# Whole-row expert loads, moved preparations, a half-wise spread and reordered steps in a two-layer transformer kernel

### Which function is being tuned?

```python
# second layer, attention, per chunk of 128 tokens (state S carried along)
scores = einsum('bhtd,bhsd,hts->bhts', qi, ki, mask)      # mask: decay, causal
o = scale * (einsum('bhts,bhsd->bhtd', scores, vi) + einsum('bhtd,ht,bhde->bhte', qi, lam_t, S))
S = lam_T * S + einsum('bhtd,ht,bhte->bhde', ki, lam_rev, vi)
out = rmsnorm(rmsnorm(o, norm_w), proj_norm_w) @ weight_quant(proj_w).T
...
# second layer, experts: G = 8 groups, each with the weights of its dominant expert
gu = gate_up_proj[dominant_experts]     # (8, 192, 256): 96 gate rows, then 96 up rows
dn = down_proj[dominant_experts]        # (8, 256, 96)
h = einsum('th,goh->tgo', x, gu)
gate, up = split(h, 2)
y = einsum('tgi,ghi->tgh', silu(gate) * up, dn)
out = einsum('tg,tgh->th', w_tg, y)     # w_tg: top 8 of 32 gate probabilities, summed by group
```

### Which lines change?

Six things change together. The gate-up rows of an expert come in one DMA of 64 partitions with three whole rows each, and not in two of single rows; the columns of the product are therefore read in another order. The experts' numbers are loaded before the loop. The clearing of `st_q` moves behind the token work on GpSimd, which keeps one token tile of four and not two; the decay masks are made in quarters; `E5` moves into the heads, and the down rows (`D`, now `WD`) into step 1. Queries and keys are spread in halves of 256 tokens: the second half is issued behind the first two stacks, and ScalarE's copies of `QA01` wait for both. In the steps `AT1` and `OT` come earlier, VectorE reads `OC` before ScalarE, and the last step begins with its scores, which get a buffer of their own.

```diff
-        AFTER_LAST = ["AV10", "O2", "O3", "TQ0", "TQ1", "H0", "H1", "O0", "O1", "TQ2", "TP", "FP", "E5", "GT", "D0", "D1", "D2"]
+        AFTER_LAST = ["AV10", "O2", "O3", "TQ0", "TQ1", "H0", "H1", "O0", "O1", "TQ2", "TP", "GT", "FP"]
...
-                names = [moe[0], moe[1], oc, st, kv, at0, late_[0], late_[1], moe[2], late_[2], late_[3], s0, s1, at1, moe[3],
-                         s2, s3, ot, dn, po]
+                names = [moe[0], moe[1], oc, st, kv, at0, at1, *down_, late_[0], late_[1], moe[2], ot, late_[2], late_[3], s0, s1,
+                         moe[3], s2, s3, dn, po]
             else:
-                names = [oc, st, kv, at0, s0, s1, s2, s3, at1, ot, f"OC_{r}", dn, po, f"OT_{r}", f"PO_{r}"]
+                names = [s0, s1, s2, s3, oc, st, kv, at0, at1, f"OC_{r}", ot, dn, po, f"OT_{r}", f"PO_{r}"]
...
+            sp.wait_ge(dom_in, 16)
+            experts = [sp.value_load(dom[0:1, g:g + 1], min_val=0, max_val=E - 1) for g in range(G)]
...
-            with sp.Fori(0, G // 2) as n:
-                for odd in range(2):
-                    e = sp.value_load(dom[0:1, bass.ds(2 * n + odd, 1)], min_val=0, max_val=E - 1)
...
-                    sp.dma_start(at[P - cut:P] if odd else at, first_rows).then_inc(gu_in, 16)
-                    sp.dma_start(after if odd else after[0:I2 - cut], last_rows).then_inc(gu_in, 16)
+            for g, e in enumerate(experts):
+                half_ = slice(64 * (g % 2), 64 * (g % 2) + 64)
+                sp.dma_start(raw_gu[half_, 3 * (g // 2):3 * (g // 2) + 3, :],
+                             gate_up[bass.ds(e, 1)].rearrange("a (p j) d -> p (a j) d", j=3)).then_inc(gu_in, 16)
...
-            def spread(c):
+            def spread(c, rest):
+                half_ = CH // 2
...
-                        sp.dma_start(dst, stag["hl".index(which)][:, 2 * part:2 * part + 2, :].bitcast(F32)).then_inc(qk_out, 16)
-                sp.wait_ge(qk_out, 96 * (c + 1))
+                        src = stag["hl".index(which)][:, 2 * part:2 * part + 2, rest * half_:(rest + 1) * half_].bitcast(F32)
+                        sp.dma_start(dst, src).then_inc((qk_out, qk_rest_out)[rest], 16)
...
-            spread(0)
+            spread(0, 0)
+            spread_done(0, 0)
             stack(0)
             stack(1)
-            spread(1)
+            spread(0, 1)
+            spread_done(0, 1)
+            spread(1, 0)
+            spread(1, 1)
             stack(2)
+            spread_done(1, 0)
+            spread_done(1, 1)
...
-            pool.wait_ge(g_ready, last_round.ready("AV10"))
-            for n_ in range(2):
-                nc.gpsimd.memset(st_q[n_][:].bitcast(F32), 0.0).then_inc(stacks_zero, 1)
-
...
-                for t in range(4 * c + 2, 4 * c + 4):
+                for t in range(4 * c + 3, 4 * c + 4):
...
-            high(["AV10", "TQ0", "TQ1", "H0", "H1", "TQ2", "TP"], r)
+            high(["AV10"], r)
             make_decays()
             decay_masks(0)
-            high(["E5", "GT", "D0", "D1", "D2"], r)
+            high(["TQ0", "TQ1", "H0", "H1"], r)
+            decay_masks(1)
+            high(["TQ2", "TP", "GT"], r)
...
                     if c and b == 0 and name[0] == "Q":
                         act.wait_ge(qk_out, 96 * c)
+                        act.wait_ge(qk_rest_out, 96 * c)
                         act.wait_ge(qd_done, 2 * c)
...
                 elif name[:2] == "OC":
+                    act.wait_ge(r_dve, r1.read(name))
                     last = nc.scalar.activation(y_square[:, 0, :], src[:, 0:D], ACT.Square, scale=scale_y[:, i:i + 1],
                                                 accum_out=y_sums[:, i, 0:1])
...
-                if name in L1.read_by_act:
+                if name in L1.read_by_act and name[:2] != "OC":
                     dve.wait_ge(r_act, r1.acted(name))
```

More of the change, by code:

```diff
@@ L218, in transformer_kernel @@
         pb = m.take("pb", [P, NT, E])
+        lgT_place = m.next
         lgT = [m.take(f"lgT{c}", [P, CH]) for c in range(NCH)]
-        m = Memory(nc, qk1_place, vv_place)
+        m = Memory(nc, lgT_place, vv_place)
         actw1 = m.take("actw1", [P, G * I])
@@ L225, in transformer_kernel @@
         stag = [m.take(f"stag{n}", [P, 4, CH], F32R) for n in "hl"]
+        m = Memory(nc, vv_place, prob_place)
+        masked_last = m.take("masked_last", [P, H1, P])
         m = Memory(nc, prob_place, nmax_place)
@@ L313, in transformer_kernel @@
             sem(name) for name in "decay_in decays masks_done prep_done pb_done sel_done".split()]
-        state_done, qk_out, qd_done, o2_done, stacks_zero, v_wide_zero, v_wide_done = [
-            sem(name) for name in "state_done qk_out qd_done o2_done stacks_zero v_wide_zero v_wide_done".split()]
+        state_done, qk_out, qk_rest_out, qd_done, o2_done, stacks_zero, v_wide_zero, v_wide_done = [
+            sem(name) for name in "state_done qk_out qk_rest_out qd_done o2_done stacks_zero v_wide_zero v_wide_done".split()]
         st_in = [sem(f"st_in{n}") for n in range(2)]
@@ L386, in transformer_kernel @@
         XSTEPS = 11
-        ACT1 = ("X", "LG", "QA", "KA", "GU", "KV", "AT", "OC", "OT")
-        DVE1 = ("X", "RT", "QA", "KA", "GU", "KV", "SC", "AT", "OC", "ST", "DN", "OT", "PO")
+        ACT1 = ("WD", "X", "LG", "QA", "KA", "GU", "KV", "AT", "OC", "OT")
+        DVE1 = ("WD", "X", "RT", "QA", "KA", "GU", "KV", "SC", "AT", "OC", "ST", "DN", "OT", "PO")
         def projections(c):
@@ L396, in step @@
         def step(i):
-            r, late_ = i - 1, projections(1) if i == 1 else [None] * 4
+            r, late_, down_ = i - 1, [None] * 4, [None] * 3
+            if i == 1:
+                late_, down_ = projections(1), ["WD0", "WD1", "WD2"]
             moe = [f"{n}_{i}" if i < NT else None for n in ("GU0", "GU1", "GU2", "GU3")]
@@ L479, in diagonal, with of_expert @@
             return bass.AP(first_.tensor, first_.offset, [first_.ap[0], [P + D1, HALF], [1, D1]])
+        def of_expert(src, up):
+            return src[:, 0:2 * I2].rearrange("p (j e m i) -> p e m j i", j=3, e=2, m=2)[:, :, up, :, :]
         def own_columns(t):
@@ L523, in _ @@
             load_kv(0)
+            sp.dma_start(dom[:], dominant.rearrange("(a g) -> a g", a=1)).then_inc(dom_in, 16)
             sp.dma_start(raw_fc[:], w_fc.rearrange("(t p) d -> p t d", p=P)).then_inc(fc_in, 16)
@@ L557, in _ @@
             prefetch(u, Round(ROUND, banks4, START.n + u * ROUND.n, 0, 0), False)
+            sp.wait_ge(dom_in, 16)
+            experts = [sp.value_load(dom[0:1, g:g + 1], min_val=0, max_val=E - 1) for g in range(G)]
+            store_tern1(PAIRS - 1)
             sp.wait_ge(g_ready, last_round.ready("V3"))
[L561 to L565, removed]
-            sp.wait_ge(s_ready, 2 * NT * (PAIRS - 1) + NT)
-            with sp.Fori(0, G // 2) as n:
-                for odd in range(2):
-                    e = sp.value_load(dom[0:1, bass.ds(2 * n + odd, 1)], min_val=0, max_val=E - 1)
[L572 to L576, removed]
-                    sp.dma_start(at[P - cut:P] if odd else at, first_rows).then_inc(gu_in, 16)
-                    sp.dma_start(after if odd else after[0:I2 - cut], last_rows).then_inc(gu_in, 16)
+            sp.wait_ge(s_ready, 2 * NT * (PAIRS - 1) + NT)
+            for g, e in enumerate(experts):
+                half_ = slice(64 * (g % 2), 64 * (g % 2) + 64)
+                sp.dma_start(raw_gu[half_, 3 * (g // 2):3 * (g // 2) + 3, :],
+                             gate_up[bass.ds(e, 1)].rearrange("a (p j) d -> p (a j) d", j=3)).then_inc(gu_in, 16)
             sp.wait_ge(tern1_out, 16 * PAIRS)
@@ L582, in _ @@
                 sp.dma_start(colw[:, k:k + 1], qkv_norm_w[k * P:(k + 1) * P].rearrange("(p a) -> p a", a=1)).then_inc(decay_rows_in, 16)
+            sp.dma_start(mg_i[:], merge.partition_broadcast(P)).then_inc(gate_in, 16)
+            sp.dma_start(graw[:], gate_w).then_inc(gate_in, 16)
             sp.dma_start(tern1[:], tern_dram.ap()).then_inc(tern_in, 16)
             sp.wait_ge(s_ready, 2 * NT * PAIRS)
-            with sp.Fori(0, G) as n:
-                e = sp.value_load(dom[0:1, bass.ds(n, 1)], min_val=0, max_val=E - 1)
-                sp.dma_start(raw_dn[:, :, bass.ds(n, 1), :],
+            for g, e in enumerate(experts):
+                sp.dma_start(raw_dn[:, :, g:g + 1, :],
                              down[bass.ds(e, 1)].rearrange("a (m p) i -> p m a i", p=P)).then_inc(dn_in, 16)
@@ L613, in spread, with spread_done @@
                     for n, which in enumerate(copies):
[L614 to L617 removed]
+                        dst = bass.AP(scratch.tensor, scratch.offset + part * D * 3 * TOK + n * TOK + c * CH + rest * half_,
+                                      [[3 * TOK, P], [P * 3 * TOK, 2], [1, half_]])
+                        src = stag["hl".index(which)][:, 2 * part:2 * part + 2, rest * half_:(rest + 1) * half_].bitcast(F32)
+                        sp.dma_start(dst, src).then_inc((qk_out, qk_rest_out)[rest], 16)
```

(80 more changed lines are left out.)

18 lines of the change are left out of this document (6 added, 12 removed).

### What did one profiled run look like?

How to read it: one execution, slowest core, us unless ns; L and a number is a source line. 1 busy time by engine, 2 the same in 40 slices (tenths; PEclk the granted TensorE clock), 3 DMA queues, 4 the chain that set the end, 5 groups by cost and what they waited for, 6 DMA issues and landing times.

```text
span 757.1 us, 13939 instructions
## 1 busy us (share of the span) xinstructions
PE 691.3 (91%) x4418; PEld 608.1 (80%) x4418; DVE 521.6 (69%) x1162; ACT 381.6 (50%) x832; POOL 199.7 (26%) x307
## 2 busy tenths in 40 slices
PE   3599999999999999999999999999958696999996
PEld 2388788888888888888888788888847685999896
DVE  5776678767677866777776678767646785556644
ACT  3556637645564665466455636745544571223222
POOL 2323103301420241133023104302323454123113
PEclk9789999999999999999999999999979787999999
DMA  8400100010010001001000100100032029833510
GB/s 277 152 2 15 60 1 14 20 39 0 14 59 0 0 21 52 0 14 54 5 0 14 59 0 14 31 0 1 21 98 56 1 103 211 194 49 50 76 31 14
DMA packets 38141, 34.49 MB, mean 46 GB/s; under 512 B 4930, under 2 KB 34402, under 8 KB 37858
## 3 DMA queue, kind: packets, MB, share of 16 engines
q1 hardware_dynamic: 38114, 34.15, 17.5%
HBM read 24.18 MB, written 9.96 MB: 45 GB/s over the span
## 4 chain that ended last, share of the span: by engine, by line
PE 74%; DVE 14%; ACT 4%; issue 3%; SPq 2%; DMA 2%; POOL 1%; DVEq 0%; POOLq 0%
PE gp L1408 11%; PE gp L1409 10%; PE gp L1410 10%; PE tp L1414 8%; PE sc L1463 5%; PE sc L1458 4%; PE sc L1459 4%; PE tp L1747 3%; PE gp L1414 2%; DVE masked L1301 2%; PE tp L1532 2%; PE tp L1408 2%; PE tp L1410 2%; PE tp L1409 2%; PE sc L1461 1%
## 5 line engine op out<-in xcount | busy, mean ns | idle before, releaser
L681 POOL TENSOR_SCALAR prob<-prob,rinv 128x1024 f32<-128x1024 f32 (+7 forms) x128 | 95.9, 751 | 218.7 <-DVE rinv L1113 218.7
L839 ACT ACTIVATE prob<-sc,nmax 128x1024 f32<-128x1024 f32 (+7 forms) x128 | 95.3, 745 | 86.3 <-DVE nmax L1108 86.3
L1108 DVE TENSOR_REDUCE nmax<-sc 128x1 f32<-128x1024 f32 (+7 forms) x128 | 96.5, 754 | 56.4 <-PE sc L1463 55.3
L1414 PE MATMUL tp<-ident,prob 128*128 128x128 f32 x576 | 83.9, 275 | 3.4 <-DVE pT1l L1121 2.7
L1414 PEld LDWEIGHTS tp<-ident,prob 128*128 128x128 f32 x576 | 68.4, 141 | 11.8 <-DVE pT1l L1121 5.4
L848 ACT ACTIVATE pT1h<-tp 128x512 fp32r<-128x512 f32 (+3 forms) x128 | 59.4, 517 | 27.2 <-PE tp L1414 27.2
L1121 DVE TENSOR_TENSOR pT1l<-tp,pT1h 128x512 fp32r<-128x512 f32 (+3 forms) x128 | 69.1, 581 | 3.3 <-ACT pT1h L848 2.8
L1408 PE MATMUL gp<-pT1h,vh 128*128 128x512 f32 (+2 forms) x128 | 50.0, 391 | 0.7
L848 ACT ACTIVATE pT0h<-tp 128x512 fp32r<-128x512 f32 (+1 forms) x64 | 27.4, 439 | 42.6 <-PE tp L1414 42.2
L1409 PE MATMUL gp<-pT1l,vh 128*128 128x512 f32 (+2 forms) x128 | 46.1, 360 | 0.0
L1410 PE MATMUL gp<-pT1h,vl 128*128 128x512 f32 (+2 forms) x128 | 45.9, 359 | 0.0
(11 more groups left out here) (477 smaller groups left out, 2080.6 us busy)
## 6 DMA issues: line engine op xcount, KB each, us to landing
qk_scratch<-stagh SPq DMA_DIRECT2D x8, 512.0 KB, 7.7
st_q<-qk_scratch SPq DMA_DIRECT2D x16, 192.0 KB, 5.2
st_k<-qk_scratch SPq DMA_DIRECT2D x16, 192.0 KB, 5.8
raw_q<-in_L_attn_W_Q_dram SPq DMA_DIRECT2D x8, 256.0 KB, 2.7
raw_k<-in_L_attn_W_K_dram SPq DMA_DIRECT2D x8, 256.0 KB, 2.8
raw_v<-in_L_attn_W_V_dram SPq DMA_DIRECT2D x8, 256.0 KB, 3.1
raw_q<-in_L_attn_W_O_dram SPq DMA_DIRECT2D x8, 256.0 KB, 2.6
qk_scratch<-stagl SPq DMA_DIRECT2D x4, 512.0 KB, 7.5
```

What stands on the lines that cost most here:

```text
L681: nc.gpsimd.tensor_scalar(prob[s % 4][:, 0:w], prob[s % 4][:, 0:w], rinv[:, s % 4:s % 4 + 1], 1.0, ALU.mult, ALU.mult).then_inc(pn_done, 1)
L839: nc.scalar.activation(prob_view(prob[s % 4], TILE[s]), score_view(sc[s % 2], TILE[s]), ACT.Exp, bias=nmax[:, s % 4:s % 4 + 1], accum_out= ...
L1108: nc.vector.tensor_reduce(nmax[:, s % 4:s % 4 + 1], score_view(sc[s % 2], i), AX.X if i < 4 else AX.XY, ALU.max, negate=True).then_inc(max ...
L1414: last = nc.tensor.transpose(g[:, k * P:(k + 1) * P], b, idn)
```

### What were the times without the change?

| what | value |
|---|---|
| median of 3 executions (lowest, highest) | 759.71 us (758.11, 760.26) |
| the profiled execution: its time, its span | 758.9 us, 757.1 us |
| busy in the span: TensorE, VectorE, ScalarE, GpSimd | 691.3, 521.6, 381.6, 199.7 us |
| chain that ended last: TensorE, VectorE, ScalarE | 74%, 14%, 4% of the span |
| 530 to 565 us: TensorE busy, granted clock | 26.07 of 35 us, 0.92 |
| 565 to 590 us: TensorE busy, granted clock | 20.33 of 25 us, 0.84 |
| 622 to 645 us: TensorE busy, DMA share | 15.48 of 23 us, 1.03 |
| 680 to 695.3 us, one step: TensorE, VectorE busy | 14.46, 9.49 of 15.3 us |

### Did it help?

New time over old: 0.9682, so faster.

The kernel after the change takes 735.17 us (median of 4 runs, 734.97 to 736.06), the kernel before in the same job 759.81 us (758.11 to 760.26). The ratio is 0.9682, 95% interval 0.9665 to 0.9699: 24.6 us less. The forecast was 747.0 us with a range of 740 to 753; the direction was right, the gain about twice as large.

The account below looks back on a forecast made before the run. TensorE was taken to end the stages, so its waits were summed: 8 + 5 + 1.5 - 3 = 11.5 us, plus about 1 us of clock. From 759.7 us that gave 747 us, range 740 to 753.

Parts of the forecast that it names:

- Gate-up rows: End of the last attention round: TensorE's 8.9 us wait for raw_gu goes, as transfers land before needed; 8 us gained.
- 1 us of clock: Behind the vanished wait, TensorE's clock falls less; about 1 us more gained.
- The clearing on GpSimd: Before the projections: clearing, with masks and down rows, leaves the way of x; together about 2.8 us off its wait.
- Tokens and masks: Before the projections: TensorE's 3.5 us wait for x loses about 2.8 us as clearing, masks and down rows move away.
- The spread in halves: Second projection's copies start some 10 us later; first chunk's output about 3 us later, even after 2.8 us gained at x.
- Steps: Six steps: TensorE's waits for yTl (3.6 us) and aTl (1.9 us) go, as transposes move ahead of scores; 5 us gained.
- Last step: In the last step, early scores cut TensorE's 2.8 us wait for masked by about 1.5 us.

### Why was the prediction right in direction and too small by half?

The main cause of the measured 24.6 us (759.81 to 735.17 us) is that TensorE no longer waits at the end of the last attention round for the gate-up rows of the experts: it waited 8.9 us, and that stage became 10.9 us shorter. With those transfers put back alone the kernel took 743.2 us, 8.0 us more (8.9 by the ratios to the kernel before). The second cause is nearly as large, the order of the steps: put back alone, 742.7 us, 7.5 us more.

- **Gate-up rows, forecast 8 us and 1 us of clock: right, a little small.** The stage gave 10.9 us. What the forecast left open was which half of the edit did it. With the numbers of the experts loaded early, but two transfers of single rows as before, the kernel took 735.0 us, the same as with whole rows; row length and number of transfers did not matter here. A loop that loads a number in front of each pair and computes the destinations stretched the sixteen issues from 9.8 to 16.1 us; the two are not told apart. With the old transfers back the stage was 7.6 us longer, 5.9 us of waiting and, by that, 1.7 us of work behind it, at a granted clock of 0.56 (0.54 before, 1.00 after). The other 3 us of the stage are what that kernel kept: it waited 5.9 and not 8.9 us, as its first issue came 2.0 us earlier and its issues took 1.1 us less than in the kernel before.
- **The clearing on GpSimd: the step that failed.** The forecast counted the clearing as something that leaves the way of the tokens and nothing else. It had slowed VectorE: the two scalings of the hidden layer took 2.24 and 2.25 us beside it and 0.75 us each after, and TensorE, which waited 3.9 us for them, went through the output products at a granted clock of 0.71 (1.00 after). That is 2.4 us up to the scalings and 2.3 us of output products behind them (8.95 and 6.68 us), none of it in the sum. With the clearing put back alone one scaling took 3.13 us, the clock was 0.69 again, and the kernel took 738.6 us (four runs of 735.7 to 740.8). That is still below the forecast's range, so this term does not make up the miss by itself.
- **Tokens and masks, forecast 2.8 us off TensorE's 3.5 us wait for the tokens: about right in size, not by that wait.** The wait fell only to 3.0 us, and one of 1.1 us for GpSimd's token tile was new. But the way from the end of the output products to the first token transposes became 2.2 us shorter (5.46 to 3.23 us). The wait shows little of it, since the transposes of weights that TensorE did ahead of it have left too and the wait starts sooner. From the scaling to the end of the first projection 5.7 us were gained, of which 2.3 are the output products above. Masks and the reading of the gate weights put back alone cost 1.4 us in that stage.
- **The spread in halves, forecast to cost: right.** The forecast was a first chunk 3 us later net of 2.8 us gained ahead of it, 5.8 us in the stage itself; it took 28.1 us and not 23.6, 4.6 us more. The mechanism is the one forecast: the copies of the second projection waited 15.0 us for the half that queued behind two stacks. With the spread whole the kernel took 730.2 us, and that stage 24.8 us, 3.3 us less; the 1.2 us that it still stands above the 23.6 us of before no run explains. One number under it was wrong: 1 KB rows were estimated at 240 GB/s and moved at 343 in the first half and at about 385 in the second.
- **Steps, forecast 5 us from the waits for the transposed expert products and attention outputs (`aTl`, `yTl`): mechanism right, term too small.** Of the 5.5 us of these waits that the forecast read, 4.5 stood in the six steps and 1.0 at the very end of the kernel, where it stayed. The steps gave 6.1 us, 4.5 us of idle time and 1.6 us of TensorE's busy time (84.63 and 83.01 us): five became 1.3 us shorter each, and the sixth, which now holds the scores of the last chunk, 0.4 us longer. The order alone accounts for 1.2 us of a step, of which 0.7 us are those waits. TensorE is now busy for all of the 83.01 us from the first to the seventh chunk.
- **Last step, forecast 1.5 us: too small, though its order is worth just that.** The stretch between the last two chunks' sums became 3.9 us shorter. With the old order put back, that stretch took 9.93 us and not 6.87, but the step ahead and the end were 1.6 us shorter, 1.5 us net. Of the rest, the eighth chunk's sums took 4.54 us at a granted clock of 0.79 before, behind the 2.8 us wait, and 3.57 us at 1.00 after.

The range failed because nearly every term was priced by its wait alone, and the errors did not cancel: 4.7 us for the clearing and its clock, 1.9 us at the gate-up rows, 2.9 us in and behind the last step, 1.1 us in the steps, 1.2 us at the spread and 0.6 us at the tokens, all on the same side. What is not settled by a run of its own is the rest of the tokens' stage (the split of token tiles between VectorE and GpSimd, the transposes of the down rows moved to step 1) and VectorE's reading of the outputs ahead of ScalarE. Put back one at a time, the parts come to some 16 us of the 24.6 by the medians and some 21 us by the ratios, with the 5.0 or 3.6 us that the halves cost taken off.

### What carries over to other kernels?

Where the address of a transfer comes from a loaded number, load the numbers ahead of the transfers and issue these one after the other: here the loop with a load in front of each pair of issues cost some 8 us, and longer rows gave nothing. When work is moved off one engine's critical stretch, look at what the other engines ran at the same time, and price a wait with the clock behind it. When a transfer is cut so that a reader can start sooner, find out who waits for the last piece: here cutting it cost 3.3 us in its stage, because the copies that refill the buffer stand in the same in-order queue as the work that was to start sooner.

### What did the runs show of the hardware that was not expected?

- A clearing on GpSimd and a one-tensor scaling on VectorE hardly ran side by side here: the scaling took 0.75 us alone and 2.24 to 3.13 us beside the clearing, and the last scaling that started beside a clearing ended half a us behind it, in the kernel before as in the one with the clearing put back. The Trainium skill, "GPSIMD Engine Reference", section 1 Specifications, says that GpSimd's interfaces to the on-chip buffer are shared with VectorE, with contention against VectorE instructions in a 2-port performance mode or with two inputs there. The traces agree as to the contention; in which mode the scaling ran, no trace here shows. A scaling of the same shape beside GpSimd's many small comparisons took 0.84 us, hardly more than alone.
- A wait of TensorE did not always cost clock: behind 2.5 us of waiting for the masks of the last chunk its sums took 3.57 us at a granted clock of 1.00, while behind 2.8 us in the kernel before they took 4.54 us at 0.79.
- Rows of 1 KB moved as fast as rows of 2 KB where six transfers stood in the queue (382 to 387 against 375 to 389 GB/s) and at 343 GB/s where the last three of a half moved, while rows of 512 B moved at about 140 in the stacks.
